# Routing from unnormalised features, slot searches spread over the first expert steps, first scatters put off, late weights loaded singly

### What does this kernel compute?

```python
# B, S, H = 2, 256, 256 (512 tokens); E = 64 experts, I = 96, TOP_K = 8, CAPACITY = 128
def _L0_ffn_ref(hidden_states, router_weight, gate_up_proj, down_proj):
    x = hidden_states.reshape(-1, H)
    logits = x @ router_weight.T
    probs = softmax(logits, axis=-1)
    topw, topi = top_k(probs, K)
    topw = topw / sum(topw, axis=-1, keepdims=True)
    flat_e = topi.reshape(-1)
    oh = one_hot(flat_e, E)
    pos = take_along_axis(cumsum(oh, axis=0), flat_e[:, None], axis=1)[:, 0] - 1
    xe = zeros((E, C, H)).at[flat_e, pos].set(repeat(x, K, axis=0), mode='drop')
    g, u = split(einsum('ech,ehf->ecf', xe, gate_up_proj), 2, axis=-1)
    ye = einsum('eci,eih->ech', silu(g) * u, down_proj)
    y_flat = where(pos < C, ye[flat_e, minimum(pos, C - 1)], 0.0)
    return sum(y_flat.reshape(-1, K, H) * topw.reshape(-1, K)[..., None], axis=1)

x = x + tanh(g_xattn[0]) * xattn(layernorm(x), ctx_512, Wq, Wkv_expand, Wout)  # causal, 16 heads
x = x + tanh(g_ffn[0]) * _L0_ffn_ref(layernorm(x), router_weight, gate_up_proj, down_proj)
```

### Which lines change?

- The router's rows are centred once (their mean taken off), so that the logits of `x1` (x after attention, not normalised) times `rstd` are the logits before. Tiles are turned and multiplied from `x1`; statistics and normalisation run beside it. `rstd` enters as the scale of the exponentials and in `negtop`.
- `rank_place` of tile 0 is computed on ScalarE (eight Abs, one Relu of the distance); that of tile 1 on VectorE after the last `normalise_values`.
- Nine experts' slots are found singly in place of eight: five ahead of the steps, not six, then 5; 6; 7 and 8 in steps 0, 1 and 2. The four `find_ranked` come in steps 1, 3, 4, 5, and the list of all others is read in step 5, not 4.
- The spreads and scatters of experts 0 to 7 come two steps later, those of 8 to 15 one step later; the rest stay.
- The late gate/up weights are loaded one expert (192 KB) a step from step 2 on, with a semaphore for each four, not four experts (768 KB) every second step with one semaphore.
- Tiles 0 and 1 of x1 are added into the scatter's sum by an identity matmul; ScalarE copies them out, VectorE adds tiles 2 and 3, and two queues store.

```diff
+            def centre_router():
+                dve.wait_ge(router_in, 16)
+                then(v.tensor_reduce(rmean[0:E], router_sb, AX.X, ALU.add))
+                then(v.tensor_scalar(rmean[0:E], rmean[0:E], 1.0 / H, None, ALU.mult))
+                v.tensor_scalar(router_sb, router_sb, rmean[0:E], None, ALU.subtract).then_inc(router_centred, 1)
...
-            def turn_xn2(n):
-                pe.wait_ge(xn2_done, ROUTES[n][-1] + 1)
-                turn_blocks([(xn[:, t, k * P:k * P + P], turned_in(n)[:, (c * KC + k) * P:(c * KC + k + 1) * P])
+            def turn_x1(n):
+                pe.wait_ge(x1_done, n + 1)
+                turn_blocks([(x_sb[:, t, k * P:k * P + P], turned_in(n)[:, (c * KC + k) * P:(c * KC + k + 1) * P])
...
+            act.wait_ge(places_known, 1)
+            act.wait_ge(consts, n_consts[0])
+            for k in range(TOPK):
+                nc.scalar.activation(rank_place[0][:, k, :], slot1[:], ACT.Abs, bias=place8[:, k:k + 1],
+                                     scale=-1.0).then_inc(distances, 1)
             invert_sums(QUADS // 2 - 1)
+            act.wait_ge(distances, TOPK)
+            nc.scalar.activation(rank_place[0], rank_place[0], ACT.Relu, bias=one[:], scale=-1.0).then_inc(ranked_act, 1)
             for n in (1, 2):
+                keep_x1T(n)
                 spread(2 + n, tiles_of(n))
...
-                    mark_places(0)
-                    mark_places(1)
             normalise_values(QUADS // 2 - 1)
+            mark_places(1)
             residual(1)
             spread_of(1)
             residual(2)
+            choose(1)
+            spread_of(2)
             normalise(3, ROUTES[1], xn2_done)
-            spread_of(2)
+            choose(2)
             normalise(4, ROUTES[2], xn2_done)
-            choose(1)
-            place(1)
-            choose(2)
-            weigh(1)
-            place(2)
-            weigh(2)
+            for n in (1, 2):
+                place(n)
+                weigh(n)
...
+        def found_in(s):
+            return {0: (5,), 1: (6,), 2: (7, 8)}.get(s, ())
+        def spread_in(e):
+            return e + (4 if e < 8 else 3 if e < 16 else 2)
+        def scattered_in(e):
+            return spread_in(e) + 2
...
             for e in range(EARLY):
                 sp.wait_ge(y_done, e + 1)
                 sp.dma_start(ye_dram[e * CAP:e * CAP + CAP, :], y_sb[e % Y_RING]).then_inc(y_out[e % Y_RING], 16)
-                if e % 2 == 0 and late < E:
+                late = RESERVED + e - LATE_FROM
+                if RESERVED <= late < E:
                     if late == E - RANK_CHUNKS * CHUNK:
                         sp.wait_ge(all_slots, 1)
-                    load_gate(late, gate_w_late_in)
-                    late += CHUNK
+                    load_gate(late, 1, gate_w_late_in[(late - RESERVED) // CHUNK])
...
-            pe.wait_ge(x1_done, len(ROUTES))
-            stay_warm(bank[2], 2)
             for n in (1, 2):
                 count(n)
+            for t in range(SHARED):
+                nc.tensor.matmul(bank[6][:, t * H:t * H + H], ident[:], x_sb[:, t, :], start=(t == 0), stop=False,
+                                 skip_group_check=True)
...
-            for e in range(SINGLES - 2):
+            stay_warm(bank[0], 5)
+            for e in range(FIRST_FOUND):
                 find_slots(e)
                 stay_warm(bank[4], 2)
-            stay_warm(bank[4], 6)
...
-                if s == 1:
-                    find_ranked(0)
-                    find_ranked(1)
-                elif s in (3, 4):
-                    find_ranked(s - 1)
-                if 0 <= s - 4:
-                    scatter_of(s - 4)
+                for e in found_in(s):
+                    find_slots(e)
+                if s in (1, 3, 4, 5):
+                    find_ranked((1, 3, 4, 5).index(s))
+                for e in range(E):
+                    if scattered_in(e) == s and s < E:
+                        scatter_of(e)
...
-            for s in range(1, E + 3):
+            for s in range(E + 3):
                 if s < E:
                     hide(s)
-                if s == 1:
-                    read_slots(SINGLES - 1)
-                    for part in range(QT):
-                        mark_experts(1, part)
-                elif s in (2, 3):
-                    mark_places(s)
+                if s == 0:
+                    mark_slots(5)
+                    mark_slots(6)
+                    read_slots(5)
+                elif s == 1:
+                    read_slots(6)
+                    mark_slots(7)
+                    mark_slots(8)
+                elif s == 2:
+                    read_slots(7)
+                    read_slots(8)
+                    mark_experts(1, 0)
+                elif s == 3:
+                    mark_experts(1, 1)
+                    mark_places(2)
                 elif s == 4:
+                    mark_places(3)
+                elif s == 5:
                     read_ranked()
...
-            for t in range(TILES):
+            for t in range(SHARED, TILES):
                 v.tensor_tensor(xn[:, t, :], bank[6 + t // 2][:, t % 2 * H:t % 2 * H + H], x_sb[:, t, :],
-                                ALU.add).then_inc(out_done, 1)
+                                ALU.add).then_inc(out_dve, 1)
```

More of the change, by code:

```diff
@@ L52 @@
 RANKS = TILES * TOPK
-SINGLES = 8
+SINGLES = 9
+FIRST_FOUND = 5
 FAR = 1024
@@ L59 @@
 GAIN = 6
+LATE_FROM = 2
 ROWS_FROM = EARLY + 4
@@ L98, in flamingo_moe @@
         eps = sb("eps", [P, 1])
+        one = sb("one", [P, 1])
         stats = sb("stats", [P, TILES, 6])
@@ L103, in flamingo_moe @@
         negtop = sb("negtop", [P, TILES])
+        rmean = sb("rmean", [P, 1])
         sum8 = sb("sum8", [P, TILES])
@@ L159, in flamingo_moe @@
         rden = take(S)
-        xn2T = take(QT * KC * P).rearrange("p (t k n) -> p t k n", t=QT, k=KC)
+        x1T = take(QT * KC * P).rearrange("p (t k n) -> p t k n", t=QT, k=KC)
         router_sb = take(H, parts=E)
@@ L213, in flamingo_moe @@
             sem(n) for n in ("wq_in", "ctx_in", "wkv_in", "wout_in", "router_in", "gates_in"))
-        gate_w_in, gate_w_late_in, down_w_in = sem("gate_w_in"), sem("gate_w_late_in"), sem("down_w_in")
+        gate_w_in, down_w_in = sem("gate_w_in"), sem("down_w_in")
+        gate_w_late_in = [sem(f"gate_w_late_in{c}") for c in range((E - RESERVED) // CHUNK)]
         ident_built, eps_built, consts, warm_built = sem("ident_built"), sem("eps_built"), sem("consts"), sem("warm_built")
@@ L226, in flamingo_moe @@
         scored_again, exped, causal, pv_done = (sem(n) for n in ("scored_again", "exped", "causal", "pv_done"))
+        router_centred = sem("router_centred")
         den_logged, rden_done = sem("den_logged"), sem("rden_done")
@@ L235, in flamingo_moe @@
             sem(n) for n in ("onehot_done", "slots_mm", "slots_done", "rows_ready"))
-        ranked_done, ranked_mm, all_slots = (
-            sem(n) for n in ("ranked_done", "ranked_mm", "all_slots"))
+        places_known, distances, ranked_act, ranked_done, ranked_mm, all_slots = (
+            sem(n) for n in ("places_known", "distances", "ranked_act", "ranked_done", "ranked_mm", "all_slots"))
         xe_in = [sem(f"xe_in{i}") for i in range(XE_SEMS)]
@@ L300, in _, with load_gate @@
             sp.wait_ge(x_in[1], 16)
-            def load_gate(e, signal):
-                sp.dma_start(gate_w[:, e:e + CHUNK, :].rearrange("p e (c f) -> p e c f", c=KC),
-                             gate_up[e:e + CHUNK].rearrange("e (c p) f -> p e c f", c=KC)).then_inc(signal, 16)
+            def load_gate(e, n, signal):
+                sp.dma_start(gate_w[:, e:e + n, :].rearrange("p e (c f) -> p e c f", c=KC),
+                             gate_up[e:e + n].rearrange("e (c p) f -> p e c f", c=KC)).then_inc(signal, 16)
             for e in range(0, E, CHUNK):
                 if e < RESERVED:
-                    load_gate(e, gate_w_in)
+                    load_gate(e, CHUNK, gate_w_in)
                 sp.dma_start(down_w[:, e:e + CHUNK, :],
@@ L328, in _ @@
             store_weights(2)
-            late = RESERVED
             for e in range(EARLY):
@@ L357, in _ @@
             pool.memset(eps[:], EPS).then_inc(eps_built, 1)
+            const(pool.memset(one[:], 1.0))
             const(pool.memset(ones_of[:], 0.0))
@@ L400, in _ @@
                 causal_probs(i)
+            last_token, last_row = pool.to_reg(NO_TOKEN), pool.to_reg(NO_ROW)
             for t in ROUTES[0]:
@@ L526, in project @@
                 last.then_inc(projected, 1)
-            def turn_xn2(n):
-                pe.wait_ge(xn2_done, ROUTES[n][-1] + 1)
-                turn_blocks([(xn[:, t, k * P:k * P + P], turned_in(n)[:, (c * KC + k) * P:(c * KC + k + 1) * P])
-                             for c, t in enumerate(ROUTES[n]) for k in range(KC)], xn2_turned)
+            def turn_x1(n):
+                pe.wait_ge(x1_done, n + 1)
```

(89 more changed lines are left out.)

27 lines of the change are left out of this document (11 added, 16 removed).

### What did one profiled run look like?

How to read it: one execution, slowest core, us unless ns; L and a number is a source line. 1 busy time by engine, 2 the same in 40 slices (tenths; PEclk the granted TensorE clock), 3 DMA queues, 4 the chain that set the end, 5 groups by cost and what they waited for, 6 DMA issues and landing times.

```text
span 236.4 us, 5226 instructions
## 1 busy us (share of the span) xinstructions
PE 214.2 (91%) x1683; PEld 172.2 (73%) x1683; DVE 147.7 (62%) x467; ACT 105.1 (44%) x341; POOL 101.3 (43%) x139
## 2 busy tenths in 40 slices
PE   8989999999977597587999899999999999999992
PEld 2557667776544146486998899988889899999971
DVE  5465334675774836935666575665656567659795
ACT  2525553434413304234555455555555556444430
POOL 7102222222400174075455666656566560666610
PEclk9999999999998589997999999999999999999999
DMA  5699999994001043769999985655665563223322
GB/s 158 210 290 302 290 286 249 240 245 108 26 34 44 11 115 83 200 167 306 292 339 346 317 244 159 181 147 153 165 174 161 164 168 96 67 74 86 92 44 89
DMA packets 37294, 40.91 MB, mean 173 GB/s; under 512 B 3474, under 2 KB 34644, under 8 KB 37268
## 3 DMA queue, kind: packets, MB, share of 16 engines
q1 hardware_dynamic: 32836, 27.47, 41.1%
q0 software_dynamic: 4000, 12.85, 21.0%
q10 hardware_dynamic: 432, 0.26, 0.5%
HBM read 32.83 MB, written 7.74 MB: 172 GB/s over the span
## 4 chain that ended last, share of the span: by engine, by line
PE 74%; DVE 12%; issue 7%; ACT 3%; another core or an unknown queue 2%; DVEq 0%; ACTq 0%
PE bank L710 13%; PE scores L722 12%; PE scores L699 8%; PE bank L699 8%; PE scores L689 5%; PE bank L497 5%; PE bank L513 4%; PE bank L446 3%; PE scores L478 3%; PE bank L728 2%; PE bank L441 2%; DVE x_sb L1096 2%; PE bank L460 2%; PE scores L473 2%
## 5 line engine op out<-in xcount | busy, mean ns | idle before, releaser
L420 POOL DMA_INDIRECT gate_w<-xn_dram,slot_token x56 | 57.4, 1026 | 42.0 <-issue 17.9
L710 PE MATMUL bank<-y_high,scatter 128*128 128x256 f32 x156 | 48.5, 337 | 0.7 <-DVE y_low L1192 0.7
L901 ACT ACTIVATE work<-scores,gate_w 128x256 f32<-128x256 f32 x56 | 26.5, 473 | 40.8 <-PE scores L722 35.9
L722 PE MATMUL scores<-down_all,work 96*128 96x256 f32 x128 | 40.0, 394 | 3.8 <-issue 3.6
L710 PE MATMUL bank<-y_low,scatter 128*128 128x256 f32 x156 | 40.1, 283 | 0.0
L1190 DVE CAST y_high<-work 128x256 fp32r<-128x256 f32 x64 | 21.0, 328 | 23.7 <-issue 13.2
L396 POOL TENSOR_SCALAR_AFFINE_SELECT gate_w<-gate_w 128x256 f32<-128x256 f32 x32 | 12.2, 406 | 44.4 <-ACT gate_w L816 44.4
L710 PEld LDWEIGHTS bank<-y_high,scatter 128*128 128x128 f32 x156 | 29.8, 191 | 1.8 <-issue 1.1
L1187 DVE TENSOR_SCALAR scatter<-tokens,slot_token 128x256 fp32r<-128x256 f32 (+1 forms) x64 | 25.3, 396 | 7.9 <-PE bank L710 6.5
L710 PEld LDWEIGHTS bank<-y_low,scatter 128*128 128x128 f32 x156 | 29.8, 191 | 0.0
L888 ACT COPY work<-scores 128x256 f32<-128x256 f32 x64 | 24.0, 374 | 11.7 <-issue 7.7
(11 more groups left out here) (164 smaller groups left out, 318.8 us busy)
## 6 DMA issues: line engine op xcount, KB each, us to landing
gate_w<-_L_ffn_gate_up_proj_dram SPq DMA_DIRECT2D x16, 768.0 KB, 10.7
ye_dram<-work SPq DMA_DIRECT2D x50, 128.0 KB
down_all<-in_L_ffn_down_proj_dram SPq DMA_DIRECT2D x16, 384.0 KB, 9.5
gate_w<-xn_dram,slot_token POOLq DMA_INDIRECT x56
x_sb<-in_x_dram SPq DMA_DIRECT2D x2, 256.0 KB, 4.8
out_dram<-xn SPq DMA_DIRECT2D x4, 128.0 KB, 1.8
xe<-in_L_xattn_Wq_dram SPq DMA_DIRECT2D x1, 256.0 KB, 4.1
xe<-in_L_xattn_Wout_dram SPq DMA_DIRECT2D x1, 256.0 KB, 6.1
```

What stands on the lines that cost most here:

```text
L420: pool.indirect_dma_start(out=rows, out_offset=None, in_=xn2_dram, in_offset=bass.IndirectOffsetOnAxis(ap=slot_token[:, e:e + 1], axis=0), ...
L710: last = nc.tensor.matmul(bank[6 + t // 2][:, t % 2 * H:t % 2 * H + H], scatter[e % 2][:, t * P:t * P + P], (y_high, y_low)[part][e % 2][: ...
L722: nc.tensor.matmul(y_bank(e)[:, 0:H], hT[e % 2], down_w[:, e, :], start=True, stop=True).then_inc(y_mm, 1)
L901: nc.scalar.activation(y_sb[e % Y_RING], y_bank(e)[:, 0:H], ACT.Copy, scale=weight_of(e)).then_inc(y_done, 1)
```

### How fast was the old version?

| | us |
|---|---|
| median of 3 executions (lowest, highest) | 238.75 (235.97, 238.85) |
| profiled execution: its time, its span | 238.32, 236.4 |
| TensorE busy (share of the span) | 214.2 (91%) |
| VectorE, ScalarE, GpSimd busy | 147.7, 105.1, 101.3 |
| granted TensorE clock, 68 to 88 us; 99 to 113 us; 113 to 217 us | 0.74; 0.88; 1.00 |
| TensorE busy in 68 to 88; 88 to 99; 113 to 150; 150 to 202 | 14.82 of 20; 7.11 of 11; 36.12 of 37; 50.34 of 52 |
| DMA share in the same four stretches | 0.17; 0.50; 0.90; 0.56 |
| one late tile, 70.35 to 73.03: statistics, aggregate, Ln, Exp, normalise, turn, copy | 0.43, 0.18, 0.29, 0.20, 0.41, 0.44, 0.37 |
| gate/up matmuls begin, steps 0 to 8 | 87.72, 89.70, 92.22, 93.68, 98.00, 100.70, 102.59, 104.47, 108.63 |
| period of a step from 113 us on, where nothing holds it up | 1.89 |

### What was expected?

From about 113 us on TensorE sets the pace; gains lie before step 8 and in the tail. Sum 4 + 4.5 - 0.9 + 0.8 = 8.4 us off 238.75 gives 230.3 us, range 226.5 to 234.8.

### What happened to the run time?

New time over old: 0.9908, so faster.

The changed kernel takes 235.74 us at the median (233.99 to 239.47) against 238.22 us for the kernel before: a ratio of 0.9908 with a 95% interval of 0.9885 to 0.9931, about 2.2 us (2.5 us between the medians). The profiled execution took 236.47 us, its span is 234.6 us. The time moved in the direction that was forecast, but by much less, and lies outside the range of 226.5 to 234.8 us.

The account below looks back on a forecast made before the run.

Parts of the forecast that it names:

- the tail: End of the kernel: two VectorE adds less (0.66 us for two), with stores on two queues, gain 0.8 us.
- routing from x1 starts the steps 4 us sooner: Before the first step: earlier projections and weight stores bring the first gate/up matmul near 83.7 instead of 87.72 us.
- the 6.0 us from the first gather to the first gate/up matmul: Before step 0: this span was taken as unchanged, from a first gather near 77.7 us to a matmul near 83.7.
- lighter early steps and single loads: First steps, up to step 8: they win about half of 5.6 us plus the low-clock remainder, some 4.5 us.
- that 5.6 us: Before step 8: nine steps at 1.89 would have put it at about 103, but it came at 108.63 us.
- the low-clock remainder: Near step 8: time lost to the lower clock (matmul group 1.15, elsewhere 0.65 to 0.82), counted within the 4.5 us.
- wait for something outside: Before step 8 in the kernel before: ScalarE waits 1.58 us, given as part of why that step came late.
- the low clock: First ten steps: late gathers 5 to 9 idle TensorE, costing 12 us, ending near 242 us; slower given 0.03.
- the postponed scatters: Later steps: scatters put off come back there, two of 0.47 us, 0.9 us lost.

### Why the gain was under a third of what was forecast

The main cause of the measured outcome: the routing did bring the first expert step 3.7 us sooner, but the first ten expert steps, which were to gain 4.5 us, lost 1.2 us, because a stop of ScalarE that costs some 4 us there stayed as it was and a slot search between the steps held TensorE; the scatters put off and later waits took 1.5 us more. Step n is the gate/up group of expert n. The lead over the kernel before in the two profiles adds up: 3.69 at step 0, -1.20 to step 10, -1.15 to step 22, -0.31 to step 63, +0.77 in the tail, 1.80 us of 236.4 - 234.6. Each is one profile of a kernel; from step 0 to step 4, where the changed kernel took 11.04 us, three variants that alter little or nothing there (no late loads yet; nothing put off; fewer gathers ahead later on) took 10.69 to 12.42 us, so a single piece of this sum is good to about 1 us.

- **Right in size, by a path that was partly wrong: routing from x1 starts the steps 4 us sooner.** The forecast for the first gate/up matmul was 83.7 us; it came at 84.03 (at 82.15 to 84.42 us in three variants with the same instructions up to there). The projections moved from 68.59 to 67.70, 0.9 us and not 1.3, and the start of the last two weight stores from 78.56 to 75.85. The first gather was to come near 77.7 and came at 79.68, because it still waited for the last of these stores, which landed 2.3 us after its start in place of 1.4. What made up for it is a term that the text took as fixed, the 6.0 us from the first gather to the first gate/up matmul: it measured 4.35 us. Before, TensorE was busy when the rows were due, with slot searches and warm-up matmuls at the lower clock (eight of them from 85.15 to 87.04 us), and turned them 5.2 us after their gather; now it waits for them and turns them 3.5 us after. That the two misses cancel is luck.
- **Wrong: "lighter early steps and single loads should win about half of that 5.6 us plus the low-clock remainder, some 4.5 us".** It counted the stop of ScalarE near 104 us, a "wait for something outside", as half won by the single loads of 192 KB in place of 768 KB and by lighter steps. The stop goes with the gathers: once the list of all other experts is known, five gathers leave 1.3 us apart, and some 3 us later ScalarE's instructions are late one after another, with TensorE behind them. Both kernels do this, so step 7 to step 10 takes 9.57 us before and 9.75 us after, where three steps at 1.89 would take 5.67 us. With the late loads moved ten steps back the stop stayed (7.42 us, the whole kernel at a ratio of 0.9892 to the one before, against 0.9908 with the loads in place); with gathers allowed only three experts ahead it was gone (6.29 us, ratio 0.9879; that the whole kernel gained by it is not clear of noise). Part of the price is the clock's: in both kernels it fell after the stop (0.62 and 0.59 from 108 to 112 us), and in two variants whose clock stayed up there the stretch took 7.15 and 7.42 us with the stop in it. When seven gathers left in a row ahead of the first step, ScalarE's first copy came 3.1 us late; with two of the seven held it was 1.0 us late. But with five or six in a row there it was on time in both kernels, so a row of gathers is not enough by itself. What in the chip ties ScalarE to a row of gathers is open: the trace names no releaser, and the run with gathers three experts ahead changed their spacing, their number in flight and the load on the queues together. The Trainium skill's page "Runtime: NRT & Kernel Launch" (Instruction fetch mechanics) says that instruction fetch has a DMA queue of its own and is mostly hidden; that such fetches are what is late is a guess that no run here tested.
- **Wrong: the early steps are not lighter where it counts.** Between steps TensorE, which works in order, now waits for a slot search (1.56 us in step 0), and that search for VectorE's marks behind the first Silu. At the full clock, with the late loads put back to step 12 and nothing else changed, step 1 came 3.06 us after step 0; with seven lists found ahead, so that no search stands there, and the gathers held, it came 1.93 us after. Step 0 to step 4 takes 11.04 us against 10.28 before, a difference within what single profiles can show, but not the gain that was forecast; the marking of places stands in front of step 5 (1.21 us of wait) as it stood in front of step 4. With seven lists found ahead step 0 to step 4 took 9.58 us, with the gathers held as well, and at the full clock, 7.68 us.
- **Half seen: the low clock.** The text named it as the way to a slower kernel. It did fall in steps 0 and 1 (0.57 from 84 to 92 us), where before it was low in the slot searches and warm-up matmuls (0.50 from 76 to 84 us). That took part of the 2.24 us that the lead lost from step 0 to step 1: step 1 came 4.22 us after step 0, and 3.06 us at the full clock. But eight more warm-up matmuls did not bring the gain back (ratio 0.9929), and the clock first fell at about 74, 76, 84 and 90 us in four profiles with nearly the same instructions until then, each time with TensorE busy for only part of the time before. The forecast booked the low clock near step 8 as part of what is won; it was as low after the change (0.59 from 108 to 112 us, 0.62 before). The Trainium skill's "TensorE: Matmul & The Clock Gate" (What's actually happening) says that the gate's window "doesn't reset when your kernel starts"; the traces agree, in that the low stretch moves between variants whose code is the same up to there.
- **Roughly right: the postponed scatters cost 0.9 us.** Two scatters fall into each of steps 13 and 20, and these took 2.36 and 2.37 us in place of 1.89, 0.95 us together. The lead shrinks from 2.49 to 1.34 us between steps 13 and 22, with other waits in it. With nothing put off the lead at step 22 was 2.53 us in the profile, but the whole kernel was no faster (0.9944 to the kernel before, against 0.9908).
- **Right: the tail.** 0.8 us forecast, 0.77 measured: from the start of step 63 to the end of the span 13.17 us before, 12.4 after.

The failed step is thus a term of the sum, +4.5 for the first steps: it rests on the stop that follows the row of gathers, which the change leaves untouched, and on lighter steps, which the slot searches undo. With -1.2 in its place the sum is 4 - 1.2 - 0.9 + 0.8 = 2.7 us, close to the 2.5 us between the medians, though the -1.2 is read from one pair of profiles.

### What carries over to other kernels?

A stop that no engine in the profile ends is no slack to be counted as won: find first what it follows in time, here a row of gathers, by lining up several executions at the event and not at the clock. An earlier start is worth its length only if the queue behind it doesn't bunch up again at the next shared gate (here a list that sets five gathers free at once). And a piece of work moved between the steps of an in-order engine costs the latency of whoever feeds it, not its own duration: here about 1.1 us (3.06 against 1.93 us from step 0 to step 1) for matmuls of 0.25 us. A last one is of method: check each leg of a forecast path, not only its end, since here two misses of about 2 us cancelled.

### What did the runs show of the hardware?

- Indirect gathers on GpSimd that left 1.3 to 1.4 us apart, five in a row, during the expert steps were followed in six of six profiles by ScalarE instructions that came 0.2 to 2 us late each, 3.3 to 3.7 us in sum; at 1.5 to 2.2 us apart (two profiles) none did. Ahead of the first step the same rows of five or six had no late copy behind them in five profiles, and one that was 1.0 or 1.1 us late in two; a row of seven had one that was 3.1 us late. What else it takes is open.
- The mean granted clock of one kernel varied between executions from 0.971 to 0.996, and its time with it, 239.4 to 234.4 us: about 2 us for 0.01 from end to end. Over 35 executions of the changed kernel it was about 1.2 us for 0.01, with much scatter (at 0.985 its times lie between 234.7 and 236.9 us). Which of the two causes the other isn't shown: a stop of TensorE comes before a fall of the clock as well. A difference between kernels of 1 us needs many executions.
- ScalarE's Abs and Relu needed no table load beside the exponentials; eight Abs of 128x128 took 2.45 us and the Relu of 128x1024 1.13 us, about three times the 1.22 us that VectorE takes for the same tile.
